# Perceiver block on 8 cores: queries and keys projected in two column tiles, last attended product in two row halves, output product by feature halves with statistics from PSUM

## The chip, the cores and the metric

The kernel runs on 8 cores of one Trainium2 chip, as one program on each. Cores 2b and 2b + 1 share batch element b: each holds all 64 latent tokens of it and computes the last layer for its own 32. The cores don't talk to each other. The time is the device time in microseconds of the slowest core.

## The reference

The input `x` is 4 x 64 x 256, the context 4 x 1024 x 256, everything in f32. Three layers follow each other, each with a residual and a plain layer norm in front:

1. Cross attention: 16 heads of 64 features. Queries come from the normed `x`, keys and values from the context, softmax over the 1024 context rows, output product with `Wo` (1024 x 256) and bias `bo`: `x = x + softmax(q k^T / 8) v Wo + bo`.
2. Self attention over the 64 latents: 16 heads of 16 features, softmax plus a relative bias that is added after it, layer norm with gamma and beta, residual.
3. Causal self attention of the same shape, a layer norm, a residual, a gate that picks 2 of 8 experts, and for every token the experts' two-layer network (256 to 1024 to 256, relu between), a layer norm and a residual.

## The kernel before

Every engine has a program written out by hand, and they meet at counting semaphores; the order of the work on an engine is the order of its code. A, B and C are PSUM tensors of 4, 2 and 2 banks.

**Cross attention.** `queries(u)` projects pairs of heads: for a pair and each half k of the 256 features, one f32 product with 128 weight columns (two heads of 64) and 64 moving columns (the latents). Three units of 2, 2 and 4 pairs are spread over TensorE's program. ScalarE and VectorE copy the two halves of the partitions into `Qblk`. `absorb(u)` multiplies with `WkT`, so that scores can be taken against the raw context; ScalarE rounds the result into `qp_hi`, VectorE subtracts to get `qp_lo`. Scores, and later the attended products, are three passes of rounded f32 (high by high, high by low, low by high; `passes3` at lines 362 to 364, `scores` at 410 to 412). VectorE takes the row maximum, ScalarE the exponentials, `turn(p)` transposes them, ScalarE and VectorE split them into `PT_hi` and `PT_lo`.

The start of TensorE's program is `queries(0)`, `absorb(0)`, `absorb(1)`, scores of pairs 0 and 1 in two halves of 256 columns, `scores(0, 1)`, `queries(1)`, `scores(1, 1)`, `absorb(2)`, `queries(2)`, then `scores(2, 0)`, which waits for `qp_lo` of unit 2.

`attend(g, k, js)` forms, for the group g of four pairs and the feature half k, the attended context: eight context tiles j, three products each, 512 moving columns (4 pairs x 2 heads x 64 latents). `sums_out` on ScalarE copies it to `UT` in two halves, `heads_T(g, k)` multiplies with `Wv` head by head (128x64 weights, 64 moving columns, the two heads of a pair in the two column halves), `heads_out` on VectorE scales by the inverse row sums into `OT`, and `out_product(g)` multiplies with `Wo`: a pair's `OT` is the stationary operand with 64 columns, `Wo` moves with 256; even pairs write partitions 0 to 63 of bank C0, odd pairs 64 to 127. VectorE then adds the odd half and the residual (with bias) `xb`, then the even half, takes statistics (`bn_stats`, `bn_aggr`), GpSimd takes the power -1/2 of the variance, VectorE writes the normed `xn`.

The end of TensorE's program for this layer, where (g, k) are the arguments and the attended products of (1, 0) and (1, 1) are cut after four context tiles:

```python
            attend(1, 0, range(JT // 2))
            heads_T(0, 0)
            heads_T(0, 1)
            attend(1, 0, range(JT // 2, JT))
            out_product(0)
            attend(1, 1, range(JT // 2))
            heads_T(1, 0)
            attend(1, 1, range(JT // 2, JT))
            heads_T(1, 1)
            out_product(1)
```

**Self attention, twice (s = 0, 1).** TensorE transposes the normed rows, `projections(s)` computes keys and then queries (line 541: 2 column halves x 2 feature halves for each, 128 weight columns, 64 moving columns, or 32 for the queries of s = 1), VectorE spreads the keys into `kblk`, ScalarE copies the queries to `qT`, `self_scores(s)` follows. `keep_warm(n, ...)` issues n bf16 products of 128x128 by 512 columns whose results nobody reads, where TensorE would otherwise wait.

**Experts.** `hidden`, `hidden_T` and `expert_out` for two sets of four experts, each expert on its own 32 columns.

**Transfers.** All are issued by SyncE in one order. The expert weights share SBUF with the attention's data, so their issues wait on progress: `W1` for the last scores (`st_mm`) and for `av_mm` 2, the first half set of `W2` for `av_mm` 4, `b1` and the rest of `W2` for `o_mm` 4. `av_mm` counts finished attended products, `o_mm` finished halves of `heads_T`.

## Time and profile before

| | us |
|---|---|
| median of 3 runs (all: 127.6, 127.85, 128.89) | 127.85 |
| the profiled execution, its own time | 128.69 |
| its span on the slowest core (core 7) | 126.8 |
| spans of the other cores | 122.0 to 124.4 |
| TensorE busy in that span | 115.6 (91%) |
| VectorE busy | 48.6 (38%) |
| ScalarE busy | 34.7 (27%) |
| GpSimd busy | 19.0 (15%) |
| mean DMA rate over the span | 212 GB/s |

The span runs from the first to the last instruction of a core; the device time holds a little more around it. TensorE's busy time includes the warm products and counts matmuls with ends that are modelled, so starts of consecutive products are the safer measure: the distance from one start to the next is what a product costs while the engine is never idle.
### The profile page before, as it was taken

What the parts mean: (1) busy time and instruction counts of PE and PEld (TensorE: products, weight loads), DVE (VectorE), ACT (ScalarE), POOL (GpSimd) and SP (SyncE); (2) the same over time, 40 slices, a digit from 0 to 9 for tenths busy, and PEclk for the clock granted to TensorE, in tenths of its full rate; (3) what the DMA queues carried; (4) which work ended last, traced back from release to release, by engine and by line L of the source; (5) the groups of instructions that cost most, each with busy time, mean ns of one, the idle gap of its engine ahead of it and who ended that gap; (6) DMA issues with size and microseconds to landing.
All of it is one profiled execution on the core that took longest, in us unless ns stands there. A gap on an engine that the chain in (4) does not pass through costs nothing.

```text
span 126.8 us, 2102 instructions; the slowest of 8 cores (122.0 to 126.8 us)
## 1 busy us (share of the span) xinstructions
PE 115.6 (91%) x865; PEld 79.5 (63%) x865; DVE 48.6 (38%) x103; ACT 34.7 (27%) x75; POOL 19.0 (15%) x45
## 2 busy tenths in 40 slices
PE   5983599999999999999999998899999989999950
PEld 2251598988988888888776774376747522446510
DVE  0200904518596667064010003425742568420033
ACT  4001704247665566043302002004000400031300
POOL 6400000599700000000000000300130032000001
PEclk9999679999999999999999999999999999999999
DMA  1879999999600004989699942999999995000000
GB/s 24 115 189 357 367 307 180 260 282 421 266 31 0 0 5 150 233 354 429 207 362 300 408 212 83 274 398 328 295 259 295 388 419 248 10 0 0 5 0 10
DMA packets 4729, 26.85 MB, mean 212 GB/s; under 512 B 712, under 2 KB 1968, under 8 KB 3312
## 3 DMA queue, kind: packets, MB, share of 16 engines
q1 hardware_dynamic: 4720, 26.72, 64.5%
q8 instruction: 7, 0.11, 0.4%
q14 instruction: 2, 0.02, 0.0%
HBM read 26.68 MB, written 0.03 MB: 211 GB/s over the span
## 4 chain that ended last, share of the span: by engine, by line
PE 56%; issue 22%; DMA 8%; DVE 6%; POOL 3%; SPq 1%; ACT 1%; POOLq 0%; DVEq 0%
DMA ctxT_raw<-in_ctxT 8%; PE B L438 6%; PE A L410 5%; PE A L412 5%; PE A L411 5%; PE A L362 3%; PE A L364 3%; PE A L363 3%; PE C L363 3%; PE C L362 3%; PE C L364 3%; PE C L397 2%; PE C L381 2%; POOL rstd L1028 2%; PE C L484 2%
## 5 line engine op out<-in xcount | busy, mean ns | idle before, releaser
L359 PE MATMUL B<-warm 128*128 128x512 bf16 x58 | 16.9, 428 | 1.3 <-POOL warm L1039 1.3
L1028 POOL TENSOR_TENSOR rstd<-mv,pw 64x1 f32<-64x1 f32 (+1 forms) x6 | 3.3, 543 | 83.8 <-DVE mv L826 83.8
L879 DVE TENSOR_TENSOR PT_lo<-B,PT_hi 128x512 fp32r<-128x512 f32 x16 | 10.3, 683 | 6.5 <-ACT PT_hi L700 6.5
L869 DVE TENSOR_REDUCE negmax<-A 128x1 f32<-128x1024 f32 x8 | 9.8, 1221 | 7.3 <-PE A L412 7.3
L410 PE MATMUL A<-ctxT_hi,qp_hi 128*128 128x512 f32 x28 | 11.5, 412 | 0.0
L412 PE MATMUL A<-ctxT_hi,qp_lo 128*128 128x512 f32 x28 | 10.9, 391 | 0.0
L411 PE MATMUL A<-ctxT_lo,qp_hi 128*128 128x512 f32 x28 | 10.9, 391 | 0.0
L700 ACT ACTIVATE PT_hi<-B 128x512 fp32r<-128x512 f32 x16 | 8.7, 599 | 7.1 <-PE B L438 7.1
L359 PEld LDWEIGHTS B<-warm 128*128 128x128 bf16 x58 | 5.5, 108 | 8.0 <-issue 3.3
L729 ACT ACTIVATE X<-A,negmax 128x1024 f32<-128x1024 f32 x8 | 9.0, 1119 | 3.9 <-DVE negmax L869 3.9
L438 PE MATMUL B<-consts,X 128*128 128x128 f32 x64 | 8.3, 272 | 0.0
L438 PEld LDWEIGHTS B<-consts,X 128*128 128x128 f32 x64 | 7.4, 140 | 0.8
L634 PE MATMUL A<-W,xnT 128*32 128x512 f32 x64 | 7.5, 596 | 0.0
L653 PE MATMUL C<-W,hT 128*32 128x256 f32 x128 | 7.3, 380 | 0.0
L362 PE MATMUL A<-PT_hi,ctx_hi 128*128 128x512 f32 x16 | 7.0, 437 | 0.0
L362 PE MATMUL C<-PT_hi,ctx_hi 128*128 128x512 f32 x16 | 6.5, 405 | 0.0
L700 ACT ACTIVATE xnT<-B 128x128 f32<-128x128 f32 (+1 forms) x4 | 1.1, 264 | 19.5 <-PE B L369 19.5
L363 PE MATMUL A<-PT_lo,ctx_hi 128*128 128x512 f32 x16 | 6.3, 392 | 0.0
L364 PE MATMUL A<-PT_hi,ctx_lo 128*128 128x512 f32 x16 | 6.3, 392 | 0.0
L364 PE MATMUL C<-PT_hi,ctx_lo 128*128 128x512 f32 x16 | 6.2, 390 | 0.0
L363 PE MATMUL C<-PT_lo,ctx_hi 128*128 128x512 f32 x16 | 6.2, 390 | 0.0
L424 PE MATMUL A<-ctxT_hi,qp_hi 128*128 128x256 f32 x8 | 3.1, 386 | 3.4 <-DVE qp_lo L861 3.4
(151 smaller groups left out, 178.2 us busy)
## 6 DMA issues: line engine op xcount, KB each, us to landing
W<-in_W SPq DMA_DIRECT2D x8, 2048.0 KB, 15.1
self_w<-in_self_w SPq DMA_DIRECT2D x1, 1536.0 KB, 24.2
ctx_raw<-in_ctx SPq DMA_DIRECT2D x2, 512.0 KB, 15.2
Wv<-in_Wv SPq DMA_DIRECT2D x1, 1024.0 KB, 19.2
Wo<-in_Wo SPq DMA_DIRECT2D x1, 1024.0 KB, 21.0
b1bc<-in_b SPq DMA_DIRECT2D x8, 128.0 KB, 15.3
Wq<-in_Wq SPq DMA_DIRECT2D x2, 256.0 KB, 8.0
WkT<-in_WkT SPq DMA_DIRECT2D x2, 256.0 KB, 8.5
```

Source lines behind the costliest of these rows:

```text
L359: mm(free, warm[:, 0:P], warm[:, 0:free.shape[1]], start=True, stop=True)
L362: mm(dst, l_hi, r_hi, start=start, stop=False)
L363: mm(dst, l_hi, r_lo, start=False, stop=False)
L364: return mm(dst, l_lo, r_hi, start=False, stop=stop)
L410: mm(dst, qp_hi[:, p, k, :], ctxT_hi[:, h, k, :], start=(k == 0), stop=False)
L411: mm(dst, qp_hi[:, p, k, :], ctxT_lo[:, h, k, :], start=False, stop=False)
L412: last = mm(dst, qp_lo[:, p, k, :], ctxT_hi[:, h, k, :], start=False, stop=(k == KD - 1))
L438: last = nc.tensor.transpose(B[:, b, i * P:(i + 1) * P], X[:, p % XR, j * P:(j + 1) * P], ident)
L700: return nc.scalar.activation(dst, src, ACT.Copy, scale=scale)
L729: nc.scalar.activation(X[:, p % XR, :], score_banks(p).rearrange("p b n -> p (b n)"), ACT.Exp, bias=negmax[:, p:p + 1], accum_out=rowsum[: ...
L869: nc.vector.tensor_reduce(out=negmax[:, p:p + 1], in_=score_banks(p).rearrange("p b n -> p (b n)"), axis=AX_X, op=ALU.max, negate=True).th ...
L879: nc.vector.tensor_tensor(PT_lo[g][:, w, r, :], B[:, b, :].rearrange("p (j n) -> p j n", n=P), f(PT_hi[g][:, w, r, :]), sub).then_inc(lo_o ...
```

## The change

1. The query projection of the cross attention (three units) and the key and query projections of both self attentions are issued as twice as many products with 64 weight columns, which alternate between the two column halves of the array and write the same PSUM places as before.
2. `attend(1, 1)` is computed in two halves of the moving columns (pairs 4 and 5, then 6 and 7), each with 256 columns; the first goes to A bank 1, the second to C bank 1. ScalarE copies each when it is complete. TensorE's order around them changes, and `heads_T(1, 1)` and the last output product are cut into two as well. `av_mm` then reaches 5, and SyncE waits for 5 before it issues the first half set of `W2`.
3. The output product no longer puts even and odd pairs into two partition halves. Each pair's `OT` is loaded for both column halves, and each half takes 128 of the 256 output features, so all pairs accumulate in one place. The residual `xb` is brought in by a product with the identity (`out_start`) ahead of them.
4. VectorE takes the statistics of the two feature halves straight from PSUM and aggregates them together; when they are aggregated, ScalarE copies the first half and VectorE the second half into `x1`. `stats` grows from 9 to 15 columns, the constant group for epsilon moves behind the two others.
5. In the first self attention 8 warm products stand where 11 stood.

```diff
             def queries(u):
...
                 for p in QUERY_UNITS[u]:
                     for k in range(KD):
-                        last = mm(QUERY_BANK[:, p * NQ:(p + 1) * NQ], Wq[:, p // RT, k, (p % RT) * P:(p % RT + 1) * P],
-                                  xnT[:, k, :], start=(k == 0), stop=(k == KD - 1))
+                        for c in range(2):
+                            w = slice((p % RT) * P + c * DH, (p % RT) * P + (c + 1) * DH)
+                            last = mm(QUERY_BANK[c * DH:(c + 1) * DH, p * NQ:(p + 1) * NQ], Wq[:, p // RT, k, w],
+                                      xnT[:, k, :], start=(k == 0), stop=(k == KD - 1), skip_group_check=True)
...
-            def attend(g, k, js):
-
+            def attend(g, k, js, half=None):
+
+                pairs = slice(0, RT) if half is None else slice(half * RT // 2, (half + 1) * RT // 2)
...
                 for j in js:
-                    last = passes3(ATTENDED[g][:, k, :], ctx_hi[:, j, k * P:(k + 1) * P], ctx_lo[:, j, k * P:(k + 1) * P],
-                                   PT_hi[g][:, j, :, :], PT_lo[g][:, j, :, :], j == 0, j == JT - 1)
+                    last = passes3(attended(g, k, half), ctx_hi[:, j, k * P:(k + 1) * P], ctx_lo[:, j, k * P:(k + 1) * P],
+                                   PT_hi[g][:, j, pairs, :], PT_lo[g][:, j, pairs, :], j == 0, j == JT - 1)
...
-            def out_product(g):
-                if g == 0:
+            def out_start():
+
+                pe.wait_ge(xb_ok, 1)
+                for d in range(KD):
+                    mm(OUT_HALF[d], ident64[:, :], xb[:, d * P:(d + 1) * P], start=True, stop=False,
+                       skip_group_check=True)
+
+            def out_product(pairs, ready):
+
+                pe.wait_ge(ot_ok, ready)
+                if pairs[0] == 0:
                     pe.wait_ge(in_Wo, 16)
-                for r in range(RT):
-                    pair = g * RT + r
-                    if r % 2 == 0:
-                        pe.wait_ge(ot_ok, (1, 2 + r // 2)[g])
-                    last = mm((OUT_EVEN, OUT_ODD)[pair % 2], OT[:, pair, :], Wo[:, pair, :], start=(pair < 2),
-                              stop=(pair >= NPAIR - 2), skip_group_check=True)
+                for pair in pairs:
+                    for d in range(KD):
+                        last = mm(OUT_HALF[d], OT[:, pair, :], Wo[:, pair, d * P:(d + 1) * P], start=False,
+                                  stop=(pair == NPAIR - 1), skip_group_check=True)
...
             attend(1, 0, range(JT // 2, JT))
-            out_product(0)
-            attend(1, 1, range(JT // 2))
+            attend(1, 1, range(JT // 2), 0)
+            out_start()
+            out_product(range(RT), 1)
             heads_T(1, 0)
-            attend(1, 1, range(JT // 2, JT))
-            heads_T(1, 1)
-            out_product(1)
+            attend(1, 1, range(JT // 2, JT), 0)
+            attend(1, 1, range(JT // 2), 1)
+            heads_T(1, 1, range(RT // 2))
+            attend(1, 1, range(JT // 2, JT), 1)
+            out_product(range(RT, RT + 2), 2)
+            heads_T(1, 1, range(RT // 2, RT))
+            out_product(range(RT + 2, NPAIR), 3)
...
                 for i, dst, n, ready in ((1, C[:, 0, :], NQ, sk_mm), (0, B[:, 1, :], nq, sq_mm)):
                     for c in range(KD):
                         for k in range(KD):
-                            last = mm(dst[:, c * n:(c + 1) * n], self_w[:, s, i, k, c * P:(c + 1) * P], xnT[:, k, 0:n],
-                                      start=(k == 0), stop=(k == KD - 1))
+                            for h in range(2):
+                                w = slice(c * P + h * NQ, c * P + (h + 1) * NQ)
+                                last = mm(dst[h * NQ:(h + 1) * NQ, c * n:(c + 1) * n], self_w[:, s, i, k, w],
+                                          xnT[:, k, 0:n], start=(k == 0), stop=(k == KD - 1), skip_group_check=True)
...
-                keep_warm((11, 15)[s], B[:, 1, :])
+                keep_warm((8, 15)[s], B[:, 1, :])
...
-            sums_out(1, 1)
+            for half in range(2):
+                act.wait_ge(av_mm, NG * KD + half)
+                copy(UT[:, 1, 1, half * ROWS // 2:(half + 1) * ROWS // 2], attended(1, 1, half)).then_inc(ut_a, 1)
+            act.wait_ge(mv_ok, 2)
+            copy(x1[:, 0:P], OUT_HALF[0]).then_inc(x1_ok, 1)
...
             dve.wait_ge(wo_mm, 1)
-            dve.wait_ge(xb_ok, 1)
-            link(nc.vector.tensor_tensor(x1[:, :], OUT_ODD, xb[:, :], ALU.add))
-            link(nc.vector.tensor_tensor(x1[:, :], OUT_EVEN, x1[:, :], ALU.add))
-            dve.sem_inc(x1_ok, 1)
-            statistics(x1[:, :])
+            for d in range(KD):
+                link(nc.vector.bn_stats(stats[:, 6 * d:6 * (d + 1)], OUT_HALF[d]))
+            nc.vector.bn_aggr(mv[:, 0:2], stats[:, 0:15]).then_inc(mv_ok, 1)
+            norms[0] += 1
+            nc.vector.tensor_copy(x1[:, P:D], OUT_HALF[1]).then_inc(x1_ok, 1)
+            dve.wait_ge(x1_ok, 2)
             centred(x1[:, :], xn[:, :]).then_inc(xn_ok, 1)
```

## Rows read from the trace of the kernel before

**Rows 1.** the view of the cores: span of each, mean granted clock of TensorE.
```profile
core 6: 122.0 us, clock 1.000
core 7: 126.8 us, clock 0.985
```

**Rows 2.** TensorE's first scores, core 6, then 7 (start us, us).
```profile
10.57 0.39 PE L424 MATMUL A<-ctxT_hi,qp_hi 128*128 128x256 f32 x1 [0.96 <-DVE qp_lo L861]
...
13.95 0.58 PE L424 MATMUL A<-ctxT_hi,qp_hi 128*128 128x256 f32 x1 [3.40 <-DVE qp_lo L861]
```

**Rows 3.** TensorE in order of time on core 7, 128x256 products at full clock.
```profile
17.25 0.28 PE L424 MATMUL A<-ctxT_hi,qp_hi 128*128 128x256 f32 x1
...
18.20 0.28 PE L426 MATMUL A<-ctxT_lo,qp_hi 128*128 128x256 f32 x1
```

**Rows 4.** all engines in order of time, core 7, 72.2 to 81 us.
```profile
72.24 0.39 PE L364 MATMUL A<-PT_hi,ctx_lo 128*128 128x512 f32 x1
...
72.56 0.69 PE L470 MATMUL A<-UT,Wv 128*64 128x64 f32 x16
...
73.51 0.39 PE L363 MATMUL A<-PT_lo,ctx_hi 128*128 128x512 f32 x1
...
75.80 0.39 PE L364 MATMUL A<-PT_hi,ctx_lo 128*128 128x512 f32 x1
76.22 0.66 ACT L700 ACTIVATE UT<-A 128x256 f32<-128x256 f32 x2 [6.90 <-PE A L364]
...
76.66 0.73 PE L470 MATMUL A<-UT,Wv 128*64 128x64 f32 x16 [0.47 <-ACT UT L700]
77.16 0.57 DVE L895 TENSOR_TENSOR OT<-A,rinv 128x128 f32<-128x128 f32 x2 [10.94 <-PE A L470]
...
77.50 1.08 PE L484 MATMUL C<-Wo,OT 128*64 128x256 f32 x8
...
78.64 0.43 DVE L933 TENSOR_TENSOR x<-C,xb 64x256 f32<-64x256 f32 x1 [0.91 <-PE C L484]
...
80.11 0.19 DVE L826 BATCH_NORM_AGGREGATE mv<-stats 64x2 f32<-64x9 f32 x1
80.38 0.55 POOL L1028 TENSOR_TENSOR rstd<-mv,pw 64x1 f32<-64x1 f32 x1 [46.36 <-DVE mv L826]
```

**Rows 5.** TensorE in order of time, core 7, the later query products.
```profile
19.71 1.00 PE L381 MATMUL C<-xnT,Wq 128*128 128x64 f32 x8
20.52 0.48 PE L410 MATMUL A<-ctxT_hi,qp_hi 128*128 128x512 f32 x1
...
22.88 1.90 PE L381 MATMUL C<-xnT,Wq 128*128 128x64 f32 x16
24.58 0.48 PE L410 MATMUL A<-ctxT_hi,qp_hi 128*128 128x512 f32 x1
```

**Rows 6.** the chain that ended last, small products (start us, us).
```profile
64.60 1.08 PE B L470 x32
...
68.63 1.01 PE C L484 x8
...
72.63 0.61 PE A L470 x16
...
88.27 0.95 PE C L603 x16
```

**Rows 7.** ScalarE and VectorE in order of time, between `absorb(2)` and `scores(2, 0)`.
```profile
23.07 0.60 ACT L700 ACTIVATE qp_hi<-C 128x512 fp32r<-128x512 f32 x1 [0.71 <-PE C L397]
...
23.70 0.69 DVE L861 SCALAR_TENSOR_TENSOR qp_lo<-C,qp_hi 128x512 fp32r<-128x512 f32 x1 [2.25 <-ACT qp_hi L700]
```

**Rows 8.** TensorE in order of time, core 7, 64x64 weights in one half.
```profile
89.59 1.08 PE L556 MATMUL A<-consts 64*64 64x128 f32 x8
```

**Rows 9.** TensorE in order of time, core 7, projections and the warm products behind.
```profile
82.22 1.07 PE L541 MATMUL C<-xnT,self_w 128*128 128x64 f32 x8
...
84.02 0.59 PE L359 MATMUL B<-warm 128*128 128x512 bf16 x2
```

More of the change, by code:

```diff
@@ L90, in perceiver_block @@
         vec = sb(ctx, "vec", [NQ, len(VECS), D])
-        stats = sb(ctx, "stats", [NQ, 9])
+        stats = sb(ctx, "stats", [NQ, 15])
         mv = sb(ctx, "mv", [NQ, 2])
@@ L275, in perceiver_block @@
         OUT_BANK = C[:, 0, :]
-        OUT_EVEN = OUT_BANK[0:NQ, 0:D]
-        OUT_ODD = OUT_BANK[NQ:P, 0:D]
+        OUT_HALF = (OUT_BANK[0:NQ, 0:P], OUT_BANK[NQ:P, 0:P])
         def score_banks(p):
@@ L296, in heads_bank, with attended @@
             return A[:, 2 + half, 0:2 * NQ]
+        def attended(g, k, half):
+            if half is None:
+                return ATTENDED[g][:, k, :]
+            return (A, C)[half][:, 1, 0:ROWS // 2]
         def queries_of(s):
@@ L339, in _ @@
             load_set(W1, "W1", 1, in_W1)
-            sp.wait_ge(av_mm, NG * KD)
+            sp.wait_ge(av_mm, NG * KD + 1)
             load_set(W2, "W2", 0, in_W2)
@@ L459, in spread_inverses, with heads_T @@
                 mm(INVERSE_BANK, same_head[:, :], invdiag[:, :, :], start=True, stop=True).then_inc(rb_mm, 1)
-            def heads_T(g, k):
+            def heads_T(g, k, rs=range(RT)):
                 if (g, k) == (0, 0):
                     pe.wait_ge(in_Wv, 16)
-                for r in range(RT):
+                for r in rs:
                     if r % (RT // 2) == 0:
@@ L475, in heads_T @@
                         last.then_inc(o_mm, 1)
-            def out_product(g):
-                if g == 0:
-                    pe.wait_ge(in_Wo, 16)
-                for r in range(RT):
-                    pair = g * RT + r
-                    if r % 2 == 0:
-                        pe.wait_ge(ot_ok, (1, 2 + r // 2)[g])
-                    last = mm((OUT_EVEN, OUT_ODD)[pair % 2], OT[:, pair, :], Wo[:, pair, :], start=(pair < 2),
-                              stop=(pair >= NPAIR - 2), skip_group_check=True)
-                if g == NG - 1:
+            def out_start():
[6 more added lines that the diff above has]
+                if pairs[0] == 0:
+                    pe.wait_ge(in_Wo, 16)
+                for pair in pairs:
+                    for d in range(KD):
+                        last = mm(OUT_HALF[d], OT[:, pair, :], Wo[:, pair, d * P:(d + 1) * P], start=False,
+                                  stop=(pair == NPAIR - 1), skip_group_check=True)
+                if pairs[-1] == NPAIR - 1:
                     last.then_inc(wo_mm, 1)
@@ L824, in statistics @@
                     dve.wait_ge(epsilon_ok, 2)
-                link(nc.vector.bn_stats(stats[0:n, 0:6], src))
-                nc.vector.bn_aggr(mv[0:n, 0:2], stats[0:n, 0:9]).then_inc(mv_ok, 1)
+                link(nc.vector.bn_stats(stats[0:n, 6:12], src))
+                nc.vector.bn_aggr(mv[0:n, 0:2], stats[0:n, 6:15]).then_inc(mv_ok, 1)
                 norms[0] += 1
@@ L1040, in _ @@
             nc.gpsimd.memset(pw[:, :], -0.5).then_inc(power_ok, 1)
-            nc.gpsimd.memset(stats[:, 6:8], 0.0).then_inc(epsilon_ok, 1)
-            nc.gpsimd.memset(stats[:, 8:9], EPS * D).then_inc(epsilon_ok, 1)
+            nc.gpsimd.memset(stats[:, 12:14], 0.0).then_inc(epsilon_ok, 1)
+            nc.gpsimd.memset(stats[:, 14:15], EPS * D).then_inc(epsilon_ok, 1)
             nc.gpsimd.memset(ident64[:, :], 0.0).then_inc(ident64_ok, 1)
@@ L1066, in _ @@
             inverse_deviation(NQ)
-            pool.wait_ge(x1_ok, 1)
+            pool.wait_ge(x1_ok, 2)
             pool.wait_ge(xn_ok, 2)
```

## The prediction

> **What bounds the kernel now.** I read the spans of the cores first. They end between 122.0 and 126.8 us, and the reader should ask why, as only the slowest counts [rows 1]. The first scores answer it: on core 6 they start at 10.57 us and 111.4 us follow; on core 7 they start at 13.95 us and 112.85 us follow [rows 1, 2]. So a core is late because its inputs are late (TensorE idles 3.40 us before that product, against 0.96 us [rows 2]), and core 7 pays some 1.4 us more because its granted clock then falls (mean 0.985, against 1.000 [rows 1]): from 13.95 to 17.25 us its 128x256 products follow each other in 15 steps of 0.22 us, after that in steps of 0.119 us [rows 2, 3]. Nothing in this diff loads an input earlier. What follows the first scores can be shortened, by the same amount on every core, and the slowest stays the one that counts.
>
> From there I read TensorE in order of time, together with ScalarE and VectorE around each place that the diff touches. Through scores and attended products TensorE issues without a gap, so there a record taken out is time saved, unless the next instruction then waits for another engine. From the end of the attended products on, the three engines hand the work to each other, and the chain itself is the time [rows 4].
>
> **How small matmuls are priced.** Each f32 product is two records. A query product of 128 weight columns and only 64 moving columns takes 0.81 us for 8 records, 0.101 us each, and 1.70 us for 16 [rows 5]. The `heads_T` product has the very form that the change introduces (128x64 weights, 64 moving columns, the two column halves in turn): 1.08 us for 32 records, 0.61 us for 16 [rows 6]. The difference gives (1.08 - 0.61) / 16 = 0.029 us a record and a fixed 0.14 us at the end of such a block. Entering one after full-width products costs 0.09 us: 72.24 to 72.56 is 0.32 us where a 512-column product takes 0.229 us (10 steps from 73.51 to 75.80) [rows 4].
> The Trainium skill (TensorEngine Tiling (Array Packing), Key Properties) says that changing the tiling mode drains TensorE; by that rule, the trace agrees with 0.09 and 0.14 us, and without this drain the sum below would be some 0.8 us larger (0.23 in `queries(1)`, 0.23 in each pair of projections, 0.14 in Part 2).
>
> **Part 1, queries in two column tiles.** `queries(0)` ends before the context has landed on core 7, whose TensorE then idles 3.40 us [rows 2]: worth nothing; if the inputs came early it would be worth some 0.2 us. `queries(1)`: 16 records for 8, 0.61 + 0.09 = 0.70 us for 0.81: 0.11 us won. `queries(2)`: 1.08 + 0.09 = 1.17 us for 1.70 [rows 5, 6], so 0.53 us on paper. But what stands behind it is `scores(2, 0)`, and this waits for `qp_lo`. That chain does not run through `queries(2)`: `absorb(2)` ends, ScalarE rounds (23.07 us), VectorE subtracts (23.70 us, 0.69 us long, ready at 24.39) [rows 7]. The product started at 24.58 [rows 5]; it can start at 24.45 with a semaphore's 0.06 us. So 0.13 us is won and 0.40 us becomes a wait of TensorE for VectorE. Sum of part 1: 0.24 us. Bounds: 0.0, if the drain takes all of the first term and more of the second, and 0.64, if nothing of the second is lost.
>
> **Part 2, the last attended product in halves.** 24 records of 512 columns become 48 of 256. The 256-column form takes (18.20 - 17.25) / 8 = 0.119 us [rows 3]: 48 x 0.119 - 24 x 0.229 = +0.21 us. `out_start` adds four records with 64x64 weights. Nothing shows that form with alternating halves; the same form in one half takes 0.135 us a record [rows 8], the 128x64 form below 0.054 us. I take 4 x 0.054 and one more end of block, 0.14: +0.35 us, since the halves alternate; 0.2 and 0.7 are the ends. `heads_T(1, 1)` for the first half moves ahead of the last attended block: 8 x 0.029 + 0.14 = +0.38 us. `out_product` of group 0 is 16 records of 128 columns for 8 of 256; the old ones take (1.01 - 0.14) / 8 = 0.109 us [rows 6], half of that is 0.054, so 0.87 us both ways, and as it now stands in one block with `heads_T(1, 0)`, one end of block goes: -0.14 us. The attended work stands in three blocks as before, so its other switches stay. Together +0.80 us: the last attended record ends, and ScalarE's copy starts, at 76.22 + 0.80 = 77.02 us.
>
> After that the old chain is copy (to 76.66), heads, 0.50 us, to 77.16, VectorE to 77.50, output product to 78.64 [rows 4]. Copy, heads and VectorE stay as long, now for the second half alone where the old chain had both halves close behind each other. `out_product` of pairs 4 and 5 takes 8 x 0.054 = 0.43 us and fits into the 0.44 us of the copy; if this cover is gone (a slower record), every extra ns of it delays the heads. The last two pairs are 8 records of 128 columns where 8 of 256 were: 1.14 - 8 x 0.055 = 0.70 us, -0.44 us. The output is ready 0.80 - 0.44 = 0.36 us later than now.
>
> **Part 3, statistics from PSUM.** VectorE now adds twice and takes the statistics, 78.64 to 80.11, 1.47 us [rows 4]. Instead it takes two statistics of 128 columns. No statistics of that width is in the trace; VectorE's products of 128 columns take 0.29 us each (0.57 for two), the three steps of 256 now 0.49 us each [rows 4]. I take 0.29 and 0.04 to the next, as the work is of the shorter width: 0.66 us, -0.81 us, and +0.02 for five groups in the aggregation where three were. Worst case 2 x 0.49, -0.49. Both copies into `x1` wait for the aggregation (128 columns each, about 0.29 us) and end under GpSimd's 0.55 us power [rows 4], so they cost nothing; with that cover gone, 0.3 us. The addition of the residual is now in `out_start`. Parts 2 and 3 together: 0.79 - 0.36 = 0.43 us won. Ends: 1.0 won, and 0.3 lost. The eight warm products in place of eleven (0.65 us less) keep pace with this shorter chain. The waits of SP move with `av_mm` and `o_mm`: W2 is issued under a microsecond later, b1 and the second W2 behind it on the same queue by as much; they are used in the expert layer, where I read no engine that waits for a DMA: nothing. If b1 or W2 landed last there, it would cost that delay, under 1 us.
>
> **Part 4, projections.** K and Q take 82.22 to 84.02, 1.80 us, in 16 records, and the chain goes through both (ScalarE copies the queries, then the scores start) [rows 9]. 32 records take 1.08 us [rows 6]: 0.72 us, less 0.09 for entering from the warm products, 0.63 us. Twice, 1.26 us. Bounds for both: 1.1 and 1.6 (no end of block and entry on the chain).
>
> **Sum:** 0.24 + 0.43 + 1.26 = 1.93 us. The profiled execution took 128.69 us (span 126.8 and 1.9 us around it) and would take 126.76 us. The median of the runs, 127.85 us, is 0.84 us under it, mostly a matter of when inputs land; the same amount is subtracted there: 125.9 us.
>
> **Rivals.** (a) The column halves don't overlap, and it gets slower. The condition is a price, not a mishap: a record of this form costs 0.059 us where all of a block go to the same half (0.95 us for 16 [rows 6]), and 0.135 us with 128 columns [rows 8]. Then Part 4 is 32 x 0.059 + 0.09 = 1.98 us for 1.80, twice, 0.4 us lost. Part 1 loses 0.5 us by the same price. `out_start`, both output products on the chain and the one that now sticks out of its cover add 28 x 0.081 + 0.6 = 2.9 us to what Parts 2 and 3 win, 2.5 us lost. Together 3.4 us: 131.3 us. It decides from about 0.043 us a record (80 records of 64 columns and 28 of twice the length on the chain: 136 x 0.014 = 1.9 us). Against it: `heads_T` alternates in just this way at 0.029 us. The Trainium skill (TensorE: Matmul & The Clock Gate, Part 3) says that a weight load overlaps matmuls in flight only when the row group differs; by that rule, two column halves of the same rows would behave like this rival, and the `heads_T` rows speak against it. 4 in 100.
> (b) The clock. A shorter `queries(0)` makes the idle time before the first scores some 0.2 us longer, and a slowest core that kept its clock before now loses it: 1.93 - 1.4 = 0.5 us won, 127.3 us. For it: core 7. Against it: in a slowest core with late inputs the idle time is long already, and the fall is then in both. 12 in 100.
> (c) Nothing is lost at `scores(2, 0)`, or `out_start` and the statistics come at their cheap ends: 2.7 us won, 125.15 us. Against it are the two rows of ScalarE and VectorE. 12 in 100.
> (d) The reordering of Part 2 costs 1 us more than I see (a wait for a copy of ScalarE, an output product that outlasts its cover), the projections win as said: 126.9 us. 12 in 100.
> The forecast holds the remaining 60 in 100, 125.3 to 126.5 us.
>
> **The numbers.** A change of about 1% (1.3 us) is what a measurement of this kernel can tell from none. Below 126.57 us lie the forecast, (c) and a little of (b) and (d): 0.76. Within 1%: most of (b) and (d) and an edge of the forecast, 0.20. Slower: (a), 0.04. The range goes from (c) to just over (d) and leaves out (a), the dearer part of (b) and a cheap tail.
>
> **What would show it.** Right: K and Q together about 1.1 us; records of `queries(1)` done in 0.6 us; a new wait of TensorE for VectorE's `qp_lo` of 0.3 to 0.4 us ahead of `scores(2, 0)`; from the last attended record to the first statistics about 1.9 us; the copies into `x1` over before the power ends; span less start of the first scores at 109.5 us on cores with full clock. Wrong: small records over 0.043 us; statistics of 128 columns as long as those of 256; an idle TensorE ahead of `heads_T(1, 1)`; a granted clock below 1 beyond the first scores.

## The result and the profile after

Median 126.88 us against 127.87 us for the kernel before (15 executions of each, on one chip); the ratio is 0.9894, interval 0.985 to 0.9937. The forecast was 125.9 us against 127.85, a ratio of 0.985, with a range of 124.8 to 127.1 us. Faster, as forecast, but by about 1.0 to 1.4 us (the medians, the ratio) where 1.95 us were subtracted. Pairs of cores in which a mean granted clock was under 0.9 are left out of all counts of pairs below, and executions with such a core out of the mean spans and the reckoning near the end.

The cores first, as before: span and mean granted clock of each, profiled execution of the changed kernel (125.71 us).

```profile
core 0: 123.8 us, clock 0.967
core 1: 123.4 us, clock 0.967
core 2: 120.2 us, clock 0.998
...
core 7: 122.6 us, clock 0.976
```

The lowest clock of before was 0.985 [rows 1]; here two cores are at 0.967, and they are the slowest. Core 2 keeps its clock and is the one to read the work from. TensorE, ScalarE and VectorE of core 2 around the queries, in order of time (start us, us):

```profile
10.65 0.39 PE L431 MATMUL A<-ctxT_hi,qp_hi 128*128 128x256 f32 x1 [0.79 <-DVE qp_lo L887]
...
15.10 0.69 PE L388 MATMUL C<-xnT,Wq 128*64 128x64 f32 x16
...
15.72 0.50 PE L417 MATMUL A<-ctxT_hi,qp_hi 128*128 128x512 f32 x1
...
18.20 1.15 PE L388 MATMUL C<-xnT,Wq 128*64 128x64 f32 x32
18.31 0.60 ACT L722 ACTIVATE qp_hi<-C 128x512 fp32r<-128x512 f32 x1 [0.64 <-PE C L404]
18.94 0.69 DVE L887 SCALAR_TENSOR_TENSOR qp_lo<-C,qp_hi 128x512 fp32r<-128x512 f32 x1 [2.18 <-ACT qp_hi L722]
...
19.69 0.50 PE L417 MATMUL A<-ctxT_hi,qp_hi 128*128 128x512 f32 x1 [0.33 <-DVE qp_lo L887]
```

First scores at 10.65 us, span 120.2: 109.55 us follow, where 111.4 followed on core 6 of before [rows 1, 2]. `queries(1)` takes 0.62 us for 0.81 [rows 5]. Ahead of `scores(2, 0)` stands the new wait, 0.33 us for VectorE's `qp_lo`: 18.94 + 0.69 = 19.63, and the product starts 0.06 us later, as the forecast took it.

All engines of core 2 from the heads products of group 0 to the projections, weight loads left out:

```profile
59.68 1.15 PE L478 MATMUL B<-UT,Wv 128*64 128x64 f32 x32
...
65.13 0.44 PE L489 MATMUL C<-xb,ident 64*64 64x128 f32 x4
65.50 1.09 PE L499 MATMUL C<-Wo,OT 128*64 128x128 f32 x16
66.42 0.63 PE L478 MATMUL A<-UT,Wv 128*64 128x64 f32 x16
66.99 0.39 PE L367 MATMUL A<-PT_hi,ctx_hi 128*128 128x256 f32 x1
...
70.05 0.45 PE L478 MATMUL A<-UT,Wv 128*64 128x64 f32 x8
70.43 0.39 PE L367 MATMUL C<-PT_hi,ctx_hi 128*128 128x256 f32 x1
...
72.05 0.66 PE L499 MATMUL C<-Wo,OT 128*64 128x128 f32 x8
...
72.16 0.38 ACT L722 ACTIVATE UT<-C 128x256 f32<-128x256 f32 x1 [3.06 <-PE C L369]
72.60 0.45 PE L478 MATMUL A<-UT,Wv 128*64 128x64 f32 x8
...
73.10 0.29 DVE L921 TENSOR_TENSOR OT<-A,rinv 128x128 f32<-128x128 f32 x1 [2.26 <-PE A L478]
73.44 0.66 PE L499 MATMUL C<-Wo,OT 128*64 128x128 f32 x8 [0.39 <-DVE OT L921]
74.15 0.63 DVE L959 BATCH_NORM_STATS2 stats<-C 64x6 f32<-64x128 f32 x2 [0.76 <-PE C L499]
...
74.81 0.21 DVE L960 BATCH_NORM_AGGREGATE mv<-stats 64x2 f32<-64x15 f32 x1
74.95 0.23 DVE L962 COPY x<-C 64x128 f32<-64x128 f32 x1
75.06 0.27 ACT L722 ACTIVATE x<-C 64x128 f32<-64x128 f32 x1 [2.51 <-DVE mv L960]
75.10 0.55 POOL L1055 TENSOR_TENSOR rstd<-mv,pw 64x1 f32<-64x1 f32 x1 [44.21 <-DVE mv L960]
75.76 0.40 DVE L858 TENSOR_SCALAR xn<-x,mv,rstd 64x256 f32<-64x256 f32 x1 [0.58 <-POOL rstd L1055]
...
77.01 0.69 PE L563 MATMUL C<-xnT,self_w 128*64 128x64 f32 x16
77.53 0.64 PE L563 MATMUL B<-xnT,self_w 128*64 128x64 f32 x16
...
78.10 0.61 PE L364 MATMUL B<-warm 128*128 128x512 bf16 x2
```

The same on core 6 of before, the rows that are compared:

```profile
59.74 1.15 PE L470 MATMUL B<-UT,Wv 128*64 128x64 f32 x32
...
74.87 0.42 DVE L825 BATCH_NORM_STATS2 stats<-x 64x6 f32<-64x256 f32 x1
75.32 0.19 DVE L826 BATCH_NORM_AGGREGATE mv<-stats 64x2 f32<-64x9 f32 x1
...
76.17 0.40 DVE L832 TENSOR_SCALAR xn<-x,mv,rstd 64x256 f32<-64x256 f32 x1 [0.66 <-POOL rstd L1028]
```

From ScalarE's last copy (72.16) to the aggregation (74.81) it is 2.65 us, against 76.22 to 80.11, 3.89 us [rows 4]. The statistics of 128 columns take 0.63 us for both and start where the two additions stood. The copies into `x1` (ends 75.18 and 75.33) are over before the power ends (75.65). K and Q take 77.01 to 78.10, 1.09 us, against 1.80 us [rows 9]. Only from the aggregation to K is it longer: 2.20 us against 2.11 (80.11 to 82.22 [rows 4, 9]). The rows place this: VectorE's `xn` starts 0.95 us after the aggregation (74.81 to 75.76), before 0.85 us (75.32 to 76.17).

The second projections and the first expert product on core 2 (TensorE in order of time), and the same expert product on core 6 of before:

```profile
89.05 0.69 PE L563 MATMUL C<-xnT,self_w 128*64 128x64 f32 x16
...
90.65 0.45 PE L589 MATMUL A<-kblk,qT 32*32 32x128 f32 x16
...
97.92 0.63 PE L656 MATMUL A<-W,xnT 128*32 128x512 f32 x3
```
```profile
99.70 0.63 PE L634 MATMUL A<-W,xnT 128*32 128x512 f32 x3
```

From the first scores to the first expert product: 97.92 - 10.65 = 87.27 us, before 99.70 - 10.57 = 89.13 us (89.13 to 89.16 us on the six cores of before whose clock is full at the first scores): 1.87 us won. From there to the end both need 22.3 us. All that the edits win is won on this core. The transfers don't move with the work: the second W2 is issued 66.21 us after the first scores on this core (76.86), before 65.72 us (76.29 on core 6). So the experts come 2.4 us nearer to it, 0.5 us more than the work alone brings.

Now core 0, where it is lost. Windows of 1 us: busy time of each engine, then the granted clock, the share of the DMA engines and GB/s. Core 0, then core 2:

```profile
101.00:102.00 1.00, 1.00 (x16) 0.16 (x5) 0.83 (x3) 0.00 (x0) 0.00 (x0) 1.00 0.98 344
102.00:103.00 1.00, 1.00 (x10) 0.45 (x10) 0.56 (x1) 0.00 (x0) 0.00 (x0) 0.97 1.11 311
103.00:104.00 1.00, 1.00 (x12) 0.30 (x8) 0.37 (x3) 0.00 (x0) 0.00 (x0) 0.81 0.79 295
```
```profile
102.00:103.00 1.00, 1.00 (x12) 0.26 (x8) 0.59 (x3) 0.00 (x0) 0.00 (x0) 1.00 0.27 115
103.00:104.00 1.00, 1.00 (x11) 0.32 (x4) 0.18 (x1) 0.00 (x0) 0.00 (x0) 1.00 0.00 0
```

Core 0's first expert product starts at 98.70 us, core 1's at 98.36. In the same microsecond, 4.2 us later, both go to 0.81 and stay there through the dense expert work. That is neither of TensorE's two levels of 1.2 and 2.4 GHz, but 0.81 of the upper. From its first scores (11.47 us) core 0 needs 112.33 us, 2.8 us more than core 2. The page has it in one row, the granted clock in 40 slices of core 0's span:

```profile
PEclk9999999999999999999999999999999998888887
```

The work became shorter by 1.87 us, and in this execution a loss of 2.8 us fell on the cores that end last; in the profile of before it falls on none.
The Trainium skill (TensorE: Matmul & The Clock Gate, Part 1) describes a peak-current limiter that takes a whole die to 13/16 of the clock. This trace agrees with the figure (0.81); it differs on who falls, since cores 2 and 3 of the same die don't go to 0.81 under the same products.

### The profile page after: what moved, and what is told of

Its sections match the earlier page's. It is cut to its first block, busy times and chain, and to the rows that moved or that the text cites. A ratio compares the mean times of both kernels' runs of the same rounds, so it can differ in the third digit from the quotient of the medians.

```text
span 123.8 us, 2313 instructions; the slowest of 8 cores (119.8 to 123.8 us)
## 1 busy us (share of the span) xinstructions
PE 115.0 (93%) x970; PEld 79.6 (64%) x970; DVE 48.2 (39%) x103; ACT 35.2 (28%) x76; POOL 19.0 (15%) x45
## 4 chain that ended last, share of the span: by engine, by line
PE 56%; issue 24%; DVE 6%; DMA 6%; POOL 4%; SPq 1%; ACT 1%; POOLq 0%; DVEq 0%
DMA ctxT_raw<-in_ctxT 6%; PE B L445 6%; PE A L417 6%; PE A L418 5%; PE A L419 5%; PE C L367 4%; PE C L368 4%; PE C L369 4%; PE A L367 3%; PE A L369 2%; PE A L368 2%; PE C L404 2%; PE C L499 2%; POOL rstd L1055 2%; PE B L364 2%
## 5 line engine op out<-in xcount | busy, mean ns | idle before, releaser
L675 PE MATMUL C<-W,hT 128*32 128x256 f32 x128 | 9.0, 437 | 0.0
L367 PE MATMUL C<-PT_hi,ctx_hi 128*128 128x512 f32 (+1 forms) x24 | 8.9, 369 | 0.0
L368 PE MATMUL C<-PT_lo,ctx_hi 128*128 128x512 f32 (+1 forms) x24 | 8.5, 354 | 0.0
L369 PE MATMUL C<-PT_hi,ctx_lo 128*128 128x512 f32 (+1 forms) x24 | 8.5, 354 | 0.0
L656 PE MATMUL A<-W,xnT 128*32 128x512 f32 x64 | 8.2, 646 | 0.0
L675 PEld LDWEIGHTS C<-W,hT 128*32 128x32 f32 x128 | 5.6, 124 | 3.4 <-issue 0.8
L417 PEld LDWEIGHTS A<-ctxT_hi,qp_hi 128*128 128x128 f32 x28 | 5.3, 188 | 1.4 <-DVE qp_lo L887 0.5
L367 PE MATMUL A<-PT_hi,ctx_hi 128*128 128x512 f32 (+1 forms) x16 | 6.0, 375 | 0.0
L1063 POOL TENSOR_TENSOR ctx_lo<-ctx_raw,ctx_hi 128x256 fp32r<-128x256 f32 x8 | 5.9, 736 | 0.7
L419 PEld LDWEIGHTS A<-ctxT_hi,qp_lo 128*128 128x128 f32 x28 | 5.3, 188 | 1.1
```

Of the source, the lines that this page charges most:

```text
L367: mm(dst, l_hi, r_hi, start=start, stop=False)
L368: mm(dst, l_hi, r_lo, start=False, stop=False)
L369: return mm(dst, l_lo, r_hi, start=False, stop=stop)
L417: mm(dst, qp_hi[:, p, k, :], ctxT_hi[:, h, k, :], start=(k == 0), stop=False)
L419: last = mm(dst, qp_lo[:, p, k, :], ctxT_hi[:, h, k, :], start=False, stop=(k == KD - 1))
L675: last = mm(C[e * OWN:(e + 1) * OWN, s, 0:D], hT[:, s, ft, e * OWN:(e + 1) * OWN], W2[s][:, h, e, i, :], start=False, stop=(ft == FT - 1), ...
```

## The experiments

Two questions. Does each part bring its term? And what makes the clock fall, and is that why the slowest core gained less? The span and mean clock of every core are recorded for every execution (in the first comparison for the changed kernel's alone), so I count pairs of cores (0 and 1, 2 and 3, and so on) and call a pair fallen when both mean clocks lie between 0.945 and 0.974, as in each profile that shows the 0.81 in the experts. Two theories of the fall run through the expectations. The transfer theory: it comes where both cores of a pair run expert products at nearly the same time while the last W2 still arrives; the change brings the experts 1.9 us nearer to those transfers. The density theory: the column tiles and the denser attentions draw more, so the changed products themselves bring it on. The null theory: before falls as often, and chance or the chip decides. Where the expectations use letters, the transfer theory is C and the density theory D; the earlier A is that the change brings the fall on, and B is the null theory.

**The parts one at a time.** Projections alone (from before), then the queries alone (from before), then the output part alone (the changed kernel with queries and projections as before); last the changed kernel again. All on one chip.

```
-  last = mm(dst[:, c*n:(c+1)*n], self_w[:, s, i, k, c*P:(c+1)*P], xnT[:, k, 0:n], ...)
+  for h in range(2):
+      w = slice(c*P + h*NQ, c*P + (h+1)*NQ)
+      last = mm(dst[h*NQ:(h+1)*NQ, c*n:(c+1)*n], self_w[:, s, i, k, w], xnT[:, k, 0:n], ...)
```

> The kernel before with part 4 alone (projections in column tiles). Both theories agree on the work: K and Q together 1.1 us for 1.8 in each self attention, so that span less start of the first scores falls from 111.4 to about 110.0 us on a core with full clock (2 x 0.72 us). Theory A (the change, above all the small products of the projections, brings about the granted clock of 0.81 that cores 0 and 1 show in the expert layer after the change, 2.8 us on such a core): many cores with a mean clock of 0.95 to 0.97, and a time of 127 to 128 us in spite of 1.4 us less work. Theory B (the fall to 0.81 comes and goes whatever the kernel, and the kernel before has it as often): ratio to before 0.989, and the clock of before in the same runs shows as many cores at 0.95 to 0.97.

```
-  last = mm(QUERY_BANK[:, p*NQ:(p+1)*NQ], Wq[:, p//RT, k, (p%RT)*P:(p%RT+1)*P], xnT[:, k, :], ...)
+  for c in range(2):
+      w = slice((p%RT)*P + c*DH, (p%RT)*P + (c+1)*DH)
+      last = mm(QUERY_BANK[c*DH:(c+1)*DH, p*NQ:(p+1)*NQ], Wq[:, p//RT, k, w], xnT[:, k, :], ...)
```

> The kernel before with part 1 alone (queries in column tiles). Work: span less start of the first scores 111.2 us (111.4 before), with a wait of 0.33 us of TensorE for qp_lo ahead of scores(2, 0). Both theories: ratio 0.998. Theory A, if it were the queries that change the clock: more cores at 0.95 to 0.97 than before, and slower by 1 us. Theory B: as many as before.

```
 the changed kernel with these two loops as they were before (queries, projections); kept:
+  attend(1, 1, ..., half); out_start(); out_product by feature halves
+  bn_stats from OUT_HALF[d]; keep_warm((8, 15)[s], B[:, 1, :])
```

> The kernel after with queries and projections as before: parts 2 and 3 alone (attended halves, output product, statistics from PSUM, 8 warm products). Work: the first output product up to the aggregation 0.45 us shorter, 0.1 us of it given back between aggregation and the transposes; span less start of the first scores 111.05 us. Ratio 0.997 by theory B. By theory A, if it is this part that brings the fall to 0.81: 128 to 129 us, most runs with cores at 0.95 to 0.97.

The changed kernel, not edited:

> The kernel after once more, beside the single parts on the same chip. Work: span less start of the first scores 109.5 us. Theory A: half of the pairs of cores at 0.95 to 0.97 as in the first comparison, hardly any in the kernel before, ratio 0.989 for work that is 1.9 us (0.985) shorter. Theory B: before and after alike in this, and the ratio is then 0.985 where it is fast on both sides.

Measured, from the first scores to the first expert product on cores with a full clock there, and the times on this chip (before 128.19 us, 23 executions):

```
                   us between them   won    median us        ratio (interval)
before             89.14
projections alone  87.79             1.35   126.92 (6)       0.9889 (0.9811 to 0.9967)
queries alone      88.95             0.19   128.01 (12)      0.9936 (0.9875 to 0.9998)
output part alone  88.78             0.36   128.41 (12)      0.9951 (0.985 to 1.0052)
changed kernel     87.27             1.87   126.48 (6)       none taken
```

For the output part 88.78 us is read on four cores and 88.86 on a fifth; two cores with late first scores show 89.02 and 89.12.

The parts add up: 1.35 + 0.19 + 0.36 = 1.90 us. The profile of the projections alone shows it on core 6 (TensorE in order of time):

```profile
10.53 0.39 PE L424 MATMUL A<-ctxT_hi,qp_hi 128*128 128x256 f32 x1 [1.40 <-DVE qp_lo L863]
...
98.33 0.63 PE L636 MATMUL A<-W,xnT 128*32 128x512 f32 x3
```

The two small parts can't be told from one another by the median: their own work is a fifth and a third of a microsecond, and the executions of one kernel spread over more than that.

The fallen pairs of these runs: before 18 of 92, projections alone 4 of 24, queries alone 11 of 47, output part alone 10 of 46, changed kernel 10 of 22. Where the spans of a pair lie within 0.8 us: 17 of 32, 4 of 4, 9 of 17, 8 of 18, 10 of 12; in the first comparison the changed kernel had 17 of 17 (an expectation below counts one close pair less). Farther apart than 1.2 us, before had 1 of 50. So the fall exists before the change too, against theory A, and it goes with closeness of the pair's cores. The changed kernel has it more often, against theory B (10 of 22 for 18 of 92), while no part alone does. Density isn't excluded yet: the projections alone are denser, and their 4 close pairs all fell, though of 24 pairs no larger share than before's.

On this chip the falls hardly change the gain: the changed kernel's median is 1.7 us under before's, near to the forecast, and the slowest core of before was in a fallen pair in 11 of 23 executions.

**Time against transfers, first try.** Three kernels: the changed kernel with the experts delayed; before with more to transfer; the changed kernel with less.

```
 (changed kernel, delayed)
+  dve.wait_ge(xb_ok, 1)
+  for _ in range(4):
+      link(nc.vector.tensor_tensor(heads_sb[:, :], xb[:, :], xb[:, :], ALU.add))
-  keep_warm((8, 15)[s], B[:, 1, :])
+  keep_warm((17, 15)[s], B[:, 1, :])
```

> The kernel after, with four additions of VectorE (64x256, some 1.85 us together, results never used) ahead of the statistics of the cross attention and 17 warm products in place of 8: all behind comes 1.9 us later, while the transfers of W2 are issued when they were. Work: first scores to the first expert product 89.1 us (87.3 after, 89.1 before). So far both cores of a pair fell to a granted clock of 0.81 some 4 us into the experts in 26 of 28 cases in which their spans lay within 0.8 us in the kernel after, in 17 of 32 in the kernel before. Theory C (the fall comes when the expert products of both cores meet transfers of W2 that still run; the change brings the experts 1.9 us nearer to them): back to 1 in 2. Theory D (the denser self attentions, with products in column tiles, bring it): still 9 in 10.

```
 (before, an unused 0.45 MB ahead of the last W2; its buffer and semaphore not shown)
+  load(spare[:, :], a["W2"][0, 0][:, 0, :, :]..., in_spare)
   load_set(W2, "W2", 1, in_W2)
```

> The kernel before, with one more transfer of 0.45 MB (never used) ahead of the last W2 set, so that the transfers end some 1.5 us later relative to the experts, near to where they end in the kernel after. Work and its length unchanged. Theory C: pairs whose spans lie within 0.8 us fall to 0.81 in 8 or 9 of 10 cases. Theory D: in 1 of 2, as in the kernel before.

```
 (changed kernel, second W2 never loaded: experts 4 to 7 take the first set's weights, so the output is another)
-  load_set(W2, "W2", 1, in_W2)
-  W2[s][:, h, e, i, :]
+  W2[0][:, h, e, i, :]
```

> The kernel after without the second W2 set: its 4 MB are not loaded, and the products of experts 4 to 7 take the first set's weights again (their part of the output is another). The transfers end well before the experts start. Work unchanged: 87.3 us from the first scores to the first expert product, 22.3 us behind it. Theory C: hardly any pair falls to 0.81, every core stays at 1.00 in the experts, and the time is 1.5 us or more under the kernel after, 124.5 to 125 us. Theory D: 9 in 10 of the pairs within 0.8 us still fall, and the time stays at 126.5 us.

129.24, 129.39 and 127.51 us (8 executions each) beside 128.81 for before (11), without ratios. This chip can't answer. On its cores 4 to 7 the clock fell to 0.81 already during the scores and attended products, in the profiles of all three, long before the experts; before's executions there mostly have mean clocks as low on those cores (0.95 to 0.97). Its cores 0 to 3 never fell in the experts, in none of 20 pairs of before and 16 of each other kernel. On cores 0 to 3, which are free of it, the mean spans are 123.13 us (before), 123.02 (delayed), 123.12 (more transfers) and 121.4 (less transfers). The delay thus gave back what the change wins, as meant, and the extra transfer costs nothing by itself. For the cause of the fall in the experts: nothing. For the falls in the attention the traces hold a hint, not a test: on cores 4 to 7 of the three profiles each of them begins after 2 us with 229 to 438 GB/s of transfers, and none in the 9 us and more (36 to 42 us on all of them) in which a core's transfers rest and TensorE works on.

**The same three on another chip, beside the changed kernel.** Not edited:

> The kernel after, beside three variants on one chip, since the fall to 0.81 proved to differ from chip to chip (on the last one, cores 4 to 7 fell in the scores and the attended products whatever the kernel, cores 0 to 3 never in the experts). Only what a die shows that isn't disturbed earlier counts. Theories C and D: if the kernel before shows any falls in the experts here, this one shows more of them, 9 in 10 of the pairs within 0.8 us against 1 in 2. If neither kernel shows any, only the work differs: 1.9 us on every core.

> The kernel after with everything from the statistics of the cross attention on 1.9 us later and the transfers where they were. Theory C (transfers that still run beside the experts): falls as rare as in the kernel before. Theory D (the denser self attentions): as many as in the kernel after beside it.

> The kernel before with 0.45 MB more of transfers ahead of the last W2 set. Theory C: more falls in the experts than the kernel before beside it. Theory D: as many.

> The kernel after without the second W2 set (experts 4 to 7 take the first set's weights again, so their part of the output is another). Theory C: no falls in the experts, and on chips where the kernel after has them a time some 1.5 us under it. Theory D: as many as in the kernel after.

```
                         fallen pairs  within 0.8 us  median us     ratio (interval)
before                   5 of 84       5 of 32        127.04 (21)
changed kernel           8 of 24       6 of 10        125.58 (6)    none taken
  delayed                5 of 24       2 of 7         128.74 (6)    none taken
before, more transfers   9 of 44       7 of 13        127.71 (11)   1.0116 (1.0038 to 1.0193)
changed, less transfers  0 of 48       0 of 14        125.26 (12)   0.983 (0.9776 to 0.9883)
```

Of the changed kernel 6 of 10 close pairs fell and of before 5 of 32, where 9 in 10 and 1 in 2 were expected: the direction held, the rates didn't. The changed kernel again, the view of the cores of its profiled execution:

```profile
core 0: 124.1 us, clock 0.970
core 1: 124.2 us, clock 0.958
core 2: 120.0 us, clock 0.998
```

And without the second W2, windows of 2 us on core 0 behind its first expert product (98.94 us):

```profile
100.00:102.00 2.00, 2.00 (x24) 0.59 (x16) 1.79 (x8) 0.02 (x1) 0.00 (x0) 1.00 0.00 0
102.00:104.00 2.00, 2.00 (x22) 0.71 (x18) 1.02 (x4) 0.00 (x0) 0.00 (x0) 1.00 0.00 0
104.00:106.00 2.00, 2.00 (x20) 1.01 (x16) 0.69 (x1) 0.61 (x2) 0.00 (x0) 1.00 0.00 0
```

The products are the same and as dense (TensorE busy 2.00 of 2.00), the DMA columns are empty, the clock stays at 1.00. Core 1 started its experts 0.9 us from core 0 here, so the profile alone proves little; the counts carry the argument: none of 48 pairs fell, against 8 of 24, and none of 14 close ones, against 6 of 10. That speaks against the density theory as a sufficient cause, and the run of before with more transfers speaks against it as a necessary one: no column tile of the change is in it, and it fell in 9 of 44 pairs for 5 of 84, and was slower by 1.2%. Both go the way of the transfer theory. The delayed kernel doesn't settle anything: 5 of 24 lies between, though its transfers end 1.5 to 6 us after the first expert product, much as in before (1 to 6 us). So the denser products may add their part, and nine more warm products make this kernel denser still.

Another expectation was missed: that without transfers the kernel would be 1.5 us under the changed one. It was 0.3 us under. The slowest core, with spans of 121.4 to 126.0 us, was in no fallen pair; in the profiled execution it was core 4, which starts its scores at 11.82 us at half clock. Against before the ratio of 0.983 is near to what the forecast had for the edits (0.985), in a run in which no pair fell.

Nor must a core's own transfers still run when its clock falls. The queries alone had a fallen pair of cores 6 and 7; core 7's windows of 1 us:

```profile
102.00:103.00 1.00, 1.00 (x12) 0.15 (x4) 0.65 (x2) 0.00 (x0) 0.00 (x0) 1.00 0.00 0
...
105.00:106.00 1.00, 1.00 (x9) 0.66 (x6) 0.52 (x1) 0.00 (x0) 0.00 (x0) 0.81 0.00 0
```

Its transfers ended 2.7 us before its clock fell (104.7 us), while core 6 still moved 131 GB/s in that microsecond.

**A version that might beat both.** The b1 loads moved ahead, so that less is left to transfer under the experts; for the room, the buffers are laid out in another order, and the second W2 waits for the last output product as well.

```
   load_set(W1, "W1", 1, in_W1)
+  for e in range(NE):
+      load(b1bc[...], a["b1"][e].partition_broadcast(OWN), in_b1)
   ...
   sp.wait_ge(o_mm, 4)
-  for e in range(NE):
-      load(b1bc[...], ...)
+  sp.wait_ge(wo_mm, 1)
   load_set(W2, "W2", 1, in_W2)
```

> The kernel after, but b1 (1 MB, 8 transfers) is loaded right behind the second W1 set, into the space of the exponentials, instead of between the two W2 sets, and the second W2 set waits for the last output product. Nothing is left out. The transfers stood nearly still between the W1 set and W2 (127 GB/s from 68 to 72 us where 344 were moved before), so they should end some 2.5 to 3 us earlier: 3 to 4 us after the start of the experts in place of 4.5 to 7.5. Work: 87.3 us from the first scores to the first expert product, as after. Theory C: pairs of cores within 0.8 us fall to 0.81 as seldom as in the kernel before beside it, or more seldom (1 in 6 to 1 in 2 by chip), and the ratio to before is 0.985 to 0.98. Theory D: the falls stay at least twice as frequent as in the kernel before, and the ratio stays at 0.989.

128.07 us (13) beside 128.84 for before (17), ratio 0.9907 (0.9827 to 0.9988). The transfers ended 2.5 to 4.5 us after the first expert product, where they end 4.5 to 9 us after it in the three profiles of the changed kernel; yet 19 of 47 pairs fell, 9 of 11 of the close ones. But on this chip before fell as readily: 22 of 65, 15 of 17 of the close ones. The counts went as the transfer theory had them (as before), the ratio as the density theory had it (0.989). The changed kernel wasn't run on this chip, so whether it would have fallen more often is open. Against its ratio of 0.9894 elsewhere no gain is shown.

**What the fall takes from the gain.** It can be reckoned from the recorded spans. Fallen cores have mean spans of 123.4 to 124.0 us in the changed kernel, cores with a clock of 0.99 or more 120.6 to 120.9, about 2.9 us less. The traces say a little less: from the first expert product to the end fallen cores need 25.0 us for 22.3 in the first comparison and on chip 1, and 24.6 us on chip 2, where the fall comes later. Taking 2.9 us off the cores of every fallen pair and looking again for the slowest gives, an estimate, not a run (2.3 us in its place gives the same medians, as other cores are then the slowest):

```
                        median   slowest core is in a fallen pair   median without the falls
chip 1, before          128.19   11 of 23                           127.00
chip 1, changed         126.29   4 of 4                             125.21
chip 2, before          127.04   2 of 21                            126.82
chip 2, changed         125.58   5 of 6                             124.84
```

(chip 1 is that of the single parts, chip 2 that of the second transfer runs). Without the falls the change would win 1.8 and 2.0 us, the forecast's 1.93. With them the same medians are 1.9 us apart on chip 1, so there the falls take nothing from the gain, as before has them too, and 1.5 us apart on chip 2, where they take about 0.5 us. With 4 and 6 executions of the changed kernel these are rough.

In the first comparison the slowest core of the changed kernel was in a fallen pair in 9 of 14 executions, and the same reckoning makes its median 124.63 us. That is 3.2 us under before's 127.87, 1.3 us more than the work. So before too lost something there beyond what the work explains, but its cores are on record for one execution alone. How far the falls explain the gain of 1.0 to 1.4 us on that chip is therefore argued, not shown.

## Why the prediction came out as it did

**The bound: right before the experts, incomplete after.** Late inputs and the clock at the first scores still spread the cores (core 7 of after starts its scores at 12.08 us, at half clock). The step that failed stands at the end of that paragraph: "What follows the first scores can be shortened, by the same amount on every core, and the slowest stays the one that counts." The work was shortened on every core, but the slowest is now often another one: a core of a pair that falls to 0.81 in the expert layer, 2.3 to 2.8 us on such a core. The list of signs had it ("a granted clock below 1 beyond the first scores"), the rivals had not; rival (b) was a loss of clock too, of 1.4 us and at the other end of the kernel. The fall could have been a rival: the transfers under the experts were in the page of before. Before has such falls too, on three of the other chips, so the step was wrong of before as well.

**Prices of small products: right.** 16 records take 0.62 us in `queries(1)`, where 0.61 us plus an entry were reckoned. With the entry (14.79 to 15.10) and the exit (15.72 to 16.05) 0.09 us is won, not 0.11: 1.26 us in all, before 1.35 us (19.48 to 20.83 on core 7).
The Trainium skill (TensorEngine Tiling (Array Packing), Key Properties) has a change of tiling mode drain the engine; the trace agrees, with the entry of 0.1 us that also appears ahead of the second projections. The Trainium skill (TensorE: Matmul & The Clock Gate, Part 3) has weight loads overlap matmuls in flight only where the row group differs. Column halves that don't overlap would have made K and Q 1.98 us, by rival (a); the trace has 1.09. The rival's 0.059 us a record is read from products with 34 moving columns (line 603), not 64 as it says, so its price was set low; the rows speak against it all the same.

**Part 1: right.** 0.24 us forecast, 0.19 measured alone. The wait took the place of the saving in `queries(2)` as said (0.3 to 0.4 us forecast, 0.33 read).

**Parts 2 and 3: right to the aggregation, 0.07 us short in sum.** Ahead of ScalarE's last copy +0.80 us was forecast. Measured: from the first heads product to the aggregation the changed kernel takes 15.13 us (59.68 to 74.81) and before, on core 6, 15.58 (59.74 to 75.32), 0.45 us won; 1.24 us of that is won behind the copy (3.89 - 2.65; forecast 0.44 + 0.81 - 0.02 = 1.23), so 0.79 us was added ahead of it. `out_start` took 0.37 us for 0.35, `out_product(0)` 0.92 for 0.87, `heads_T(1, 1)` in its new place 0.38 for 0.38, the statistics 0.63 for 0.66. From ScalarE's last copy to the first statistics it is 1.99 us, for about 1.9 in the list of signs. Behind the aggregation 0.09 us was given back, which the forecast didn't have; alone the part wins 0.36 us for 0.43. It is given back between the aggregation and VectorE's `xn`; why was not tested.

**Part 4: right, 0.09 us small.** 1.26 us forecast, 1.35 measured alone. From K to the scores 0.72 us went in the first projections (77.01 to 78.63, 1.62 us, for 2.34), and 0.73 in the second, which paid 0.1 us of entry ahead of K. I had subtracted an entry from both.

**The sum and the time.** 1.93 us forecast, 1.87 read, 109.55 us from the first scores to the end where 109.5 was written down. The time itself is in the range and 1 us above the number. The range held it because it reached to cases (b) and (d), of which the profile shows neither: one core has half clock at its first scores, where before has two, and the reordering cost what was said. That the time fell inside is luck; another loss, unforeseen, was small enough for it.

**How far the cause is shown.** Shown: the work became shorter by the sum, and with the second W2 left out no pair falls, on the one chip where the changed kernel beside it does. Supported, by counts on that chip: more transfers, more falls. Argued: that the falls are what the first comparison lacks of the gain. Not settled: why chips differ so much (before alone fell in 0 of 20, cores 4 to 7 left out, 5 of 84, 18 of 92 and 22 of 65 pairs), which of the transfers' ends or their rate counts, whether the denser products add to it, and why a pair acts together. An exception is in the profile of before: its cores 2 and 3 start the experts 0.36 us apart, with transfers ending 6 and 2.5 us later, and don't fall.

## What to carry to other kernels

Price small matmuls from a block of the same form in the same trace, entry and exit included; the sum then holds to a few hundredths of a microsecond. But shortening the work moves it against everything that runs by its own clock, such as the transfers of the next layer's weights: ask what will now overlap with what, and on how many cores at once. With eight cores and the slowest counting, read the span and clock of every core before giving a median, and price a loss that strikes some cores only as one that strikes the slowest.

## What the runs showed of the hardware

- The clock falls to 0.81 for a pair of neighbouring cores at the same moment, 4 to 6.7 us after the first expert product, and stays for the rest of the expert layer: 2.8 us on top of 22.3, or 2.3 us where it came at 6.5. In every profile that shows it in the experts, the two cores' first expert products lay within 0.6 us of each other; not every such pair fell. On one chip it came in the attention instead, on cores 4 to 7, in the profiles of three kernels.
- Column halves in turn cost 0.029 us a record, for queries and projections as for the heads. Statistics of 128 columns from PSUM take 0.31 us (0.63 for two), against 0.42 us for one of 256 from SBUF in the chain of before.
